# Lambda convolution on one core: the query matmuls from 32-row tiles to 64-row tiles, and the TensorE loop written out over four pairs

## The chip, the core and the metric

One core of a Trainium2 chip runs the whole kernel. The metric is the device time of one execution in microseconds (us). TensorE (PE) does the matmuls, VectorE (DVE), ScalarE (ACT) and GpSimd (POOL) the element-wise work, and SyncE (SP) issues the transfers.

## The reference, cut to what matters

```python
x_norm  = group_norm(x)                         # x is (32, 128, 32, 32), read as b, n=1024, d=128
keys    = softmax(x_norm @ Wk.T, axis=1)        # k_dim = 16
values  = bn(x_norm @ Wv.T)                     # v = 32
queries = bn(x_norm @ Wq.T)                     # h = 4 heads of 16
content_lambda   = einsum('bmk,bmv->bkv', keys, values)
position_lambdas = einsum('nmk,bmv->bnkv', E, values)
out = x + einsum('bknh,bkv->bhvn', queries, content_lambda) \
        + einsum('bknh,bnkv->bhvn', queries, position_lambdas)
```

Nearly all of the arithmetic is in `position_lambdas`: for each of the 1024 positions n, a contraction over m = 1024 of E with the values of all 32 images.

## The kernel before

A tile is 8 positions (`TN`) times 16 key channels, 128 rows. Two tiles make a pair, and there are 64 pairs (`PAIRS`), four to a block (`PPB`), 16 blocks (`BLOCKS`).

**Products.** For a pair, the position lambdas are a 2 by 2 block product, done as 7 products (`NP`, a Strassen form) instead of 8. A product is 12 matmuls (4 slices of m, each as hi*hi, lo*hi and hi*lo of operands that are split in two fp32r parts), 128 rows by 512 columns, line 1109; so there are 84 a pair. DVE adds the sums out of PSUM (`ps_a`) into `pos`, with `content` added: `evacuate_head` (L784), `evacuate_u2`, `u3`, `c21` (L789), `c22` (L801), `c11` (L806) and `c12` (L814). `bank_a` is used again by product 3 after `evacuate_u2` has read it. ACT and DVE make the fp32r parts of E for the next pair (`split_hi` L562, `split_lo` L702); POOL makes the sums of E blocks (L453 to L464) and `q_diag` (L468), which spreads the queries of a tile on a diagonal over the 8 positions.

**Query.** `query(p)` contracts `pos` with `q_diag` over the 128 rows (n, k). For each of 2 tiles and 8 groups g it takes 4 blocks a, each 32 columns of `pos` against 32 columns of `q_diag`; block a goes to output partitions 32a to 32a+31. That is 64 matmuls a pair in plain fp32; the profile counts each as two, 128 a pair and 8192 in all (L1125). All outputs of a pair lie in the first 512 columns of `ps_b`. DVE adds them to `res`, the part of x that is already loaded, in one instruction over 128 partitions and 512 elements (`add_out`, L834). In the last pair alone it is four instructions of 32 partitions, so that each quarter can be stored at once.

**Order.** On PE: product 0 of pair p, then `query(p-1)`, then products 1 to 6. Pair 2 is written out, pairs 3 to 63 are a hardware loop with one pair in its body (L1164), 61 passes. On DVE within a pair: `evacuate_c12` of the pair before, `split_lo` 6, `evacuate_head`, `split_lo` 0 of the next pair, `add_out(p-1)`, `evacuate_u2`, `split_lo` 1 and 2, `evacuate_u3`, `c22`, and so on. `query(p)` waits for all of pair p's evacuations, for `q_diag`, and for `add_out(p-1)`, which frees `ps_b`. POOL's `q_diag` of the next pair waits for the query. The other engines' loops have four pairs in their bodies already. SP stores a block of `res` once its last `add_out` is counted in `res_added`.

Lines of other phases that are referred to: L1050 (content lambdas, 64-row output tiles, 128 columns), L1058 (sums, 128 rows, one column) and L1066 (spread of the content, 128 rows, 256 columns), all plain fp32 as the query is.

Of the kernel before, what the change touches and what calls it, by code (L numbers as in the profile page):

```python
# [5 lines left out]
def lambda_conv_kernel(nc: bass.Bass, x, Wq, Wk, Wv, E, gamma_v, beta_v, gamma_q, beta_q, out):  # L6
# [21 lines left out]
    ALU = mybir.AluOpType  # L28
# [3 lines left out]
    P = 128  # L32
# [6 lines left out]
    V = Wv.shape[0]  # L39
    A = P // V  # L40
    G = B // A
# [4 lines left out]
    TN = P // KD  # L46
    TILES = N // TN
    PAIRS = TILES // 2
    HALF = P // 2
    BANK = 512  # L50
# [3 lines left out]
    PPB = 4  # L54
    BLOCKS = PAIRS // PPB
# [12 lines left out]
    def sb(name, shape, dt=f32, stack=ctx):  # L68
        return stack.enter_context(nc.sbuf_tensor(name, shape, dt))

    with ctx:
# [61 lines left out]
        res = sb("res", [P, G * NH, 2 * BN])  # L133
# [27 lines left out]
        ps_b = ctx.enter_context(nc.psum_tensor("ps_b", [P, 2, BV], f32))  # L161
# [47 lines left out]
        def sem(name):  # L209
            return ctx.enter_context(nc.semaphore(name))  # L210
# [65 lines left out]
        res_added = sem("res_added")  # L276
# [376 lines left out]
        def _(dve):  # L653
# [171 lines left out]
            def add_out(p, new_block, each=False):  # L825

                if new_block:
                    dve.wait_ge(res_loaded, (p // PPB) * (16 * A) + 16 * A)
                dve.wait_ge(queried, p + 1)
                r = res[:, :, bass.ds((p % (2 * PPB)) * (2 * TN), 2 * TN)].rearrange("v f (t n) -> v f t n", t=2)  # L830
                s = ps_b[:, 0, 0:BANK].rearrange("v (t f n) -> v f t n", t=2, n=TN)
                for a in range(A if each else 1):
                    rows = slice(a * V, (a + 1) * V) if each else slice(0, P)
                    nc.vector.tensor_tensor(r[rows], s[rows], r[rows], ALU.add).then_inc(res_added, 1)  # L834

            def lam_scale():
                dve.wait_ge(lam_summed, 1)
# [36 lines left out]
            for j in range(J):  # L874
                ins = nc.vector.bn_aggr(v_mv[:, j], v_stats[:, j].rearrange("p a s -> p (a s)"))
# [58 lines left out]
            for n in range(3, NP - 1):  # L934
                split_lo(2, n, 0)
            add_out(0, new_block=True)

            def pair(p, i, second, last):
                if not second:
                    evacuate_c12(p - 1)  # L940
                split_lo(p, 6, i % 2)
                evacuate_head(p)
                if not last:
                    split_lo(p + 1, 0, (i + 1) % 2)
                add_out(p - 1, new_block=(i == 1))
                evacuate_u2(p)
                if not last:
                    split_lo(p + 1, 1, (i + 1) % 2)
                    split_lo(p + 1, 2, (i + 1) % 2)
                evacuate_u3(p)  # L950
                evacuate_c22(p)
                if not last:
                    split_lo(p + 1, 3, (i + 1) % 2)
                evacuate_c11(p)
                if not last:
                    split_lo(p + 1, 4, (i + 1) % 2)
                evacuate_c21(p)
                if not last:
                    split_lo(p + 1, 5, (i + 1) % 2)
# [6 lines left out]
            for i in range(PPB):  # L966
                pair((BLOCKS - 1) * PPB + i, i, False, i == PPB - 1)
            evacuate_c12(PAIRS - 1)
            add_out(PAIRS - 1, new_block=False, each=True)

        @block.tensor
        def _(pe):
# [107 lines left out]
            def plain_sums(p, j, passes, last=False):  # L1080
                half, slots_of = j // MJ, FIRST_SLOTS[p]
                for at, (tile, col, bank) in enumerate(((1, 1, bank_d), (1, 0, bank_c), (0, 0, bank_a), (0, 1, bank_b))):
                    hi = v_hi[:, (0, 4)[half] + col, j % MJ]
                    if j < MJ and col == 1:
                        lo = v_hi[:, B12_LO_SLOT, j]
                    else:
                        lo = b_lo[:, j, col * BC:(col + 1) * BC]
                    slot = slots_of[2 * half + tile]
                    if p == 1 and j == 0:
                        pe.wait_ge(evacuated, (4, 5, 6, 7)[at])  # L1090
                    for n, (e, v) in enumerate(((e_hi, hi), (e_lo, hi), (e_hi, lo))):
                        if n in passes:
                            ins = nc.tensor.matmul(bank, e[:, slot, j % MJ].rearrange("p n k -> p (n k)"), v,  # L1093
                                                   start=(j == 0 and n == 0), stop=(j == J - 1 and n == 2),
                                                   skip_group_check=True)
                    if last:
                        ins.then_inc(first_summed, 1)
                return ins

            def product(p, i, first):  # L1100

                pe.wait_ge(e_lo_ready, p * NP + i + 1)
                pe.wait_ge(evacuated, p * NP + EVACUATED_BEFORE[i])
                if first and i in (1, 2, 3, 5):
                    pe.wait_ge(t_lo_ready, {1: 1, 2: 2, 3: 3, 5: 4}[i])
                hi, lo = value_hi(i), value_lo(i)
                for j in range(MJ):
                    for n, (e, v) in enumerate(((e_hi, hi), (e_lo, hi), (e_hi, lo))):
                        ins = nc.tensor.matmul(BANK_OF[i], e[:, i, j].rearrange("p n k -> p (n k)"), v[:, j],  # L1109
                                               start=(STARTS[i] and j == 0 and n == 0),  # L1110
                                               stop=(STOPS[i] and j == MJ - 1 and n == 2), skip_group_check=True)
                ins.then_inc(product_done, 1)

            def query(p, first=False):

                pe.wait_ge(evacuated, p * NP + NP)
                pe.wait_ge(q_diag_ready, p * 2 + 2)
                if not first:
                    pe.wait_ge(res_added, p)
                for t in range(2):  # L1120
                    for g in range(G):
                        for a in range(A):
                            cols = slice((g * A + a) * V, (g * A + a + 1) * V)
                            to = ps_b[a * V:(a + 1) * V, 0, (t * G + g) * V:(t * G + g + 1) * V]
                            ins = nc.tensor.matmul(to, pos[:, t, cols], q_diag[:, t, cols], start=True, stop=True)  # L1125
                ins.then_inc(queried, 1)

# [8 lines left out]
            for j in range(MJ):  # L1136
                ins = plain_sums(0, j, (2,))
# [10 lines left out]
            for j in range(MJ):  # L1148
                ins = plain_sums(1, j, (0, 1, 2))
            ins.then_inc(half_done, 1)  # L1150
            average_queries()
            for j in range(MJ, J - 1):
                plain_sums(1, j, (0, 1, 2))
            query(0, first=True)
            plain_sums(1, J - 1, (0, 1, 2), last=True)

            def pair(p, first=False):
                product(p, 0, first)
                query(p - 1)
                for i in range(1, NP):  # L1160
                    product(p, i, first)

            pair(2, first=True)
            with pe.Fori(3, PAIRS) as p:  # L1164
                pair(p)
            query(PAIRS - 1)

# [21 lines left out]
```

## Time and profile before

| | |
|---|---|
| median of 3 runs | 1472.26 us (1472.16 to 1472.43) |
| the profiled execution, its time | 1472.43 us |
| its span | 1470.7 us |
| mean granted TensorE clock | 0.992 |
| PE busy | 1426.4 us (97%) |
| DVE busy | 887.2 us (60%) |
| POOL busy | 672.7 us (46%) |
| ACT busy | 419.6 us (29%) |

The span runs from the first to the last instruction of the profiled execution; its time is 1.7 us longer. Busy time of PE counts overlapping matmuls once. PE is the matmul and PEld the weight load that goes ahead of it.

### The profile page before, as it was taken

To read this page: it belongs to the slowest core of one execution; us is meant where nothing else is said; L and a number is where in the kernel's file an instruction comes from. 1 tells how busy PE (TensorE), PEld (TensorE's weight loads), DVE (VectorE), ACT (ScalarE), POOL (GpSimd) and SP (SyncE) were. 2 spreads that over 40 slices of the span, in tenths; PEclk is the share of its full clock that TensorE was granted. 3 is DMA by queue.
4 is the path that set the end of the run, shared out by engine and by line. 5 is a ranking of instruction groups with operands and counts; after the bars stand their busy time and mean duration, and the time that the engine had idled before them with its cause. 6 is when DMAs were issued, how large, how long until landed. Compare 5 with 4: busy or idle time off the path is not lost.

```text
span 1470.7 us, 36060 instructions
## 1 busy us (share of the span) xinstructions
PE 1426.4 (97%) x14539; PEld 1188.5 (81%) x14539; DVE 887.2 (60%) x1246; ACT 419.6 (29%) x721; POOL 672.7 (46%) x487
## 2 busy tenths in 40 slices
PE   6988799999999999999999999999999999999997
PEld 6987678888888888888888888888888888888885
DVE  7999865555555555555555555655556555555553
ACT  4774322222222222222222222222222222222220
POOL 6662454444544445443454434544355444544441
PEclk9998999999999999999999999999999999999999
DMA  8746222526234443416243343516263243425221
GB/s 288 283 169 85 60 66 57 93 64 121 64 88 69 93 93 76 93 45 121 64 104 67 78 93 90 96 37 113 64 117 68 66 91 93 93 59 91 64 57 29
DMA packets 338456, 134.62 MB, mean 92 GB/s; under 512 B 202640, under 2 KB 333824, under 8 KB 337920
## 3 DMA queue, kind: packets, MB, share of 16 engines
q1 hardware_dynamic: 338432, 134.31, 40.9%
q8 instruction: 14, 0.23, 0.1%
q14 instruction: 10, 0.08, 0.0%
HBM read 109.12 MB, written 25.17 MB: 91 GB/s over the span
## 4 chain that ended last, share of the span: by engine, by line
PE 93%; DVE 4%; POOL 1%; issue 1%; DMA 0%; ACT 0%; DVEq 0%; SPq 0%; POOLq 0%
PE ps_a L1109 81%; PE ps_b L1125 5%; PE ps_b L1001 4%; PE ps_a L991 2%; PE ps_a L1093 1%; DVE bn L672 1%; POOL q_diag L468 0%; DVE q_stats L697 0%; DVE v_nat L894 0%; DMA x_main<-in_x 0%; POOL s_buf L453 0%; POOL keys L428 0%; DVE pos L822 0%; DVE lam_diag L843 0%; DVE b_lo L712 0%
## 5 line engine op out<-in xcount | busy, mean ns | idle before, releaser
L1109 PE MATMUL ps_a<-v_hi,e_hi 128*128 128x512 f32 x1736 | 682.4, 393 | 6.7 <-DVE pos L822 6.7
L1109 PE MATMUL ps_a<-v_hi,e_lo 128*128 128x512 f32 x1736 | 676.9, 390 | 0.0
L1109 PEld LDWEIGHTS ps_a<-v_hi,e_hi 128*128 128x128 f32 x1736 | 326.3, 188 | 75.9 <-issue 7.1
L1109 PE MATMUL ps_a<-b_lo,e_hi 128*128 128x512 f32 x992 | 386.7, 390 | 0.0
L1109 PEld LDWEIGHTS ps_a<-v_hi,e_lo 128*128 128x128 f32 x1736 | 326.6, 188 | 65.9
L562 ACT ACTIVATE e_hi<-e_nat 128x512 fp32r<-128x512 f32 x310 | 196.2, 633 | 595.7 <-PE ps_a L1109 589.1
L468 POOL TENSOR_TENSOR q_diag<-qn,row_mask 128x1024 f32<-128x1024 f32 x128 | 253.4, 2002 | 156.2 <-PE ps_b L1125 154.9
L464 POOL TENSOR_TENSOR e_nat<-e_nat,s_buf 128x512 f32<-128x512 f32 x62 | 81.0, 1306 | 525.8 <-DVE e_lo L702 525.8
L789 DVE TENSOR_TENSOR pos<-ps_a,content 128x512 f32<-128x512 f32 x186 | 128.6, 692 | 302.3 <-PE ps_a L1109 302.3
L702 DVE TENSOR_TENSOR e_lo<-e_nat,e_hi 128x512 fp32r<-128x512 f32 x310 | 294.4, 950 | 1.6 <-ACT e_hi L562 1.2
L1109 PE MATMUL ps_a<-t_lo,e_hi 128*128 128x512 f32 x744 | 289.8, 390 | 0.0
L1109 PEld LDWEIGHTS ps_a<-b_lo,e_hi 128*128 128x128 f32 x992 | 186.8, 188 | 38.8
L562 ACT ACTIVATE e_hi<-s_buf 128x512 fp32r<-128x512 f32 x124 | 78.4, 633 | 347.4 <-PE ps_a L1109 343.4
L702 DVE TENSOR_TENSOR e_lo<-s_buf,e_hi 128x512 fp32r<-128x512 f32 x124 | 104.6, 844 | 108.6 <-ACT e_hi L562 108.5
L1109 PEld LDWEIGHTS ps_a<-t_lo,e_hi 128*128 128x128 f32 x744 | 139.7, 188 | 29.8
L455 POOL TENSOR_TENSOR s_buf<-s_buf,e_nat 128x512 f32<-128x512 f32 x62 | 100.6, 1623 | 4.8
L1125 PEld LDWEIGHTS ps_b<-q_diag,pos 128*32 128x32 f32 x8192 | 75.9, 109 | 25.6 <-issue 24.4
L1125 PE MATMUL ps_b<-q_diag,pos 128*32 128x32 f32 x8192 | 83.0, 198 | 2.7 <-POOL q_diag L468 1.9
L453 POOL TENSOR_TENSOR s_buf<-e_nat 128x512 f32<-128x512 f32 x62 | 82.8, 1336 | 0.0
L457 POOL TENSOR_TENSOR e_nat<-e_nat 128x512 f32<-128x512 f32 x62 | 81.2, 1310 | 0.0
L814 DVE TENSOR_TENSOR pos<-ps_a,pos 128x512 f32<-128x512 f32 x62 | 42.9, 692 | 54.7 <-PE ps_a L1109 54.7
L806 DVE TENSOR_TENSOR pos<-ps_a,head 128x512 f32<-128x512 f32 x62 | 42.9, 692 | 45.5 <-PE ps_a L1109 45.5
(124 smaller groups left out, 869.2 us busy)
## 6 DMA issues: line engine op xcount, KB each, us to landing
e_nat<-in_L_conv_E SPq DMA_DIRECT2D x128, 512.0 KB, 4.8
res<-in_x SPq DMA_DIRECT2D x64, 256.0 KB, 6.7
out_dram<-res SPq DMA_DIRECT2D x64, 256.0 KB, 4.6
x_main<-in_x SPq DMA_DIRECT2D x24, 512.0 KB, 4.5
q_dram<-q_nat SPq DMA_DIRECT2D x4, 2048.0 KB, 7.6
q_blk<-q_dram SPq DMA_DIRECT2D x32, 256.0 KB, 5.3
x_more<-in_x SPq DMA_DIRECT2D x8, 512.0 KB, 8.6
gam_q<-in_L_conv_gamma_q SPq DMA_DIRECT2D x8, 0.1 KB, 7.8
```

The source lines that it names most:

```text
L453: pool.tensor_tensor(s_buf[:, 0], e_block(slot, 1, 0), e_block(slot, 1, 1), ALU.add).then_inc(s_ready, 1)
L455: pool.tensor_tensor(s_buf[:, 1], s_buf[:, 0], e_block(slot, 0, 0), ALU.subtract).then_inc(s_ready, 1)
L457: pool.tensor_tensor(a21, e_block(slot, 0, 0), a21, ALU.subtract).then_inc(s_ready, 1)
L464: pool.tensor_tensor(a12, a12, s_buf[:, 1], ALU.subtract).then_inc(s_ready, 1)
L468: pool.tensor_tensor(q_diag[:, slot].rearrange("p (q n) -> p q n", n=TN), qn[:, slot].unsqueeze(2).to_broadcast([P, BH, TN]), row_mask[:]. ...
L562: nc.scalar.activation(e_hi[:, i], e_source(i, slot), ACT.Copy).then_inc(e_hi_ready, 1)
L702: nc.vector.tensor_tensor(e_lo[:, i], e_source(i, slot), e_hi[:, i].bitcast(f32), ALU.subtract).then_inc(e_lo_ready, 1)
L789: nc.vector.tensor_tensor(to, bank_a, content[:, cols], ALU.add).then_inc(evacuated, 1)
L806: nc.vector.tensor_tensor(pos[:, 0, left], bank_c, head[:], ALU.add).then_inc(evacuated, 1)
L1001: ins = nc.tensor.matmul(ps_b[:, i % 2, j * P:j * P + PC], x_t[:, i % 2, j * C:(j + 1) * C], w_cols[:], start=True, stop=True)
L1109: ins = nc.tensor.matmul(BANK_OF[i], e[:, i, j].rearrange("p n k -> p (n k)"), v[:, j], start=(STARTS[i] and j == 0 and n == 0), stop=(STO ...
L1125: ins = nc.tensor.matmul(to, pos[:, t, cols], q_diag[:, t, cols], start=True, stop=True)
```

## The change

Three edits. `query` issues 32 matmuls a pair instead of 64: two neighbouring blocks a are taken together, 64 columns of `pos` against 64 columns of `q_diag`, into 64 output partitions and 64 output columns. Half of each output, the products of one block with the other's queries, isn't used. The output of a pair takes twice the columns, 512 for each tile, so 1024 in place of 512. `add_out` therefore reads the used part of each block a by itself, four instructions over 32 partitions and 512 elements each, in all pairs; the count in `res_added` stays as it was. On PE, pairs 2 and 3 are written out, and the loop has four pairs in its body and 15 passes.

```diff
@@ add_out
-                r = res[:, :, bass.ds((p % (2 * PPB)) * (2 * TN), 2 * TN)].rearrange("v f (t n) -> v f t n", t=2)
-                s = ps_b[:, 0, 0:BANK].rearrange("v (t f n) -> v f t n", t=2, n=TN)
-                for a in range(A if each else 1):
-                    rows = slice(a * V, (a + 1) * V) if each else slice(0, P)
-                    nc.vector.tensor_tensor(r[rows], s[rows], r[rows], ALU.add).then_inc(res_added, 1)
+                for a in range(A):
+                    rows = slice(a * V, (a + 1) * V)
+                    r = res[rows, :, bass.ds((p % (2 * PPB)) * (2 * TN), 2 * TN)].rearrange("v f (t n) -> v f t n", t=2)
+                    s = ps_b[rows, 0].rearrange("v (t a f n) -> v a f t n", t=2, a=2, n=TN)[:, a % 2]
+                    ins = nc.vector.tensor_tensor(r, s, r, ALU.add)
+                    if each:
+                        ins.then_inc(res_added, 1)
+                if not each:
+                    ins.then_inc(res_added, 1)
@@ query
-                        for a in range(A):
-                            cols = slice((g * A + a) * V, (g * A + a + 1) * V)
-                            to = ps_b[a * V:(a + 1) * V, 0, (t * G + g) * V:(t * G + g + 1) * V]
+                        for half in range(2):
+                            cols = slice(g * P + half * HALF, g * P + (half + 1) * HALF)
+                            to = ps_b[half * HALF:(half + 1) * HALF, 0, t * BANK:(t + 1) * BANK].rearrange(
+                                "v (a g f) -> v g a f", a=2, g=G)[:, g]
                             ins = nc.tensor.matmul(to, pos[:, t, cols], q_diag[:, t, cols], start=True, stop=True)
@@ the loop of TensorE
-            pair(2, first=True)
-            with pe.Fori(3, PAIRS) as p:
-                pair(p)
+            for i in range(2, PPB):
+                pair(i, first=(i == 2))
+            with pe.Fori(1, BLOCKS) as blk:
+                for i in range(PPB):
+                    pair(blk * PPB + i)
             query(PAIRS - 1)
```

## Rows read from the trace of the kernel before

**Rows 1.** The page: the chain that ended last, by line.

```profile
PE ps_a L1109 81%; PE ps_b L1125 5%; PE ps_b L1001 4%; PE ps_a L991 2%; PE ps_a L1093 1%; DVE bn L672 1%; POOL q_diag L468 0%; DVE q_stats L697 0%; DVE v_nat L894 0%; DMA x_main<-in_x 0%; POOL s_buf L453 0%; POOL keys L428 0%; DVE pos L822 0%; DVE lam_diag L843 0%; DVE b_lo L712 0%
```

**Rows 2.** Chain piece by piece, two pairs: start us, us, what.

```profile
787.01 19.27 PE ps_a L1109 x84
806.28 1.23 PE ps_b L1125 x82
807.50 19.26 PE ps_a L1109 x84
826.76 1.23 PE ps_b L1125 x82
```

**Rows 3.** Timeline around one query: start us, us, engine, line, what, count [idle before].

```profile
805.66 0.39 PE L1109 MATMUL ps_a<-v_hi,e_lo 128*128 128x512 f32 x1
...
805.89 0.39 PE L1109 MATMUL ps_a<-b_lo,e_hi 128*128 128x512 f32 x1
...
806.21 1.19 PEld L1125 LDWEIGHTS ps_b<-q_diag,pos 128*32 128x32 f32 x128 [0.35 <-issue]
806.21 1.30 PE L1125 MATMUL ps_b<-q_diag,pos 128*32 128x32 f32 x128
...
807.48 0.47 PE L1109 MATMUL ps_a<-v_hi,e_hi 128*128 128x512 f32 x1
...
807.79 0.39 PE L1109 MATMUL ps_a<-v_hi,e_lo 128*128 128x512 f32 x1
```

**Rows 4.** Groups by line: count | busy us, mean ns of one | idle before.

```profile
L1125 PE MATMUL ps_b<-q_diag,pos 128*32 128x32 f32 x8192 | 83.0, 198 | 2.7 <-POOL q_diag L468 1.9 <-DVE pos L814 0.8
L1050 PEld LDWEIGHTS ps_b<-v_nat,keys 128*64 128x64 f32 x128 | 7.0, 137 | 0.4 <-issue 0.4
L1058 PE MATMUL ps_b<-ones,exp_sum 128*128 128x1 f32 x8 | 1.1, 253 | 0.0
L1066 PE MATMUL ps_b<-lam_diag,same_k 128*128 128x256 f32 x8 | 1.9, 379 | 0.0
```

**Rows 5.** PE's timeline in two earlier stretches, with the other fp32 matmuls.

```profile
124.08 7.21 PE L1050 MATMUL ps_b<-v_nat,keys 128*64 128x128 f32 x128
131.22 1.05 PE L1058 MATMUL ps_b<-ones,exp_sum 128*128 128x1 f32 x8
...
145.48 1.89 PE L1066 MATMUL ps_b<-lam_diag,same_k 128*128 128x256 f32 x8
```

**Rows 6.** Line 1050 by itself: duration of one, min/median/max.

```profile
L1050 PE MATMUL ps_b<-v_nat,keys x128: 272/272/324, 124.1 to 131.0; 128*64 128x128 f32 x128
```

**Rows 7.** Timeline of DVE and POOL, the same pair.

```profile
806.32 0.69 DVE L784 TENSOR_TENSOR head<-ps_a,content 128x512 f32<-128x512 f32 x1 [0.57 <-PE ps_a L1109]
806.98 0.69 DVE L702 TENSOR_TENSOR e_lo<-e_nat,e_hi 128x512 fp32r<-128x512 f32 x1
807.71 0.69 DVE L834 TENSOR_TENSOR res<-ps_b,res 128x512 f32 x1
810.48 0.69 DVE L789 TENSOR_TENSOR pos<-ps_a,content 128x512 f32<-128x512 f32 x1 [2.08 <-PE ps_a L1109]
...
807.67 3.91 POOL L468 TENSOR_TENSOR q_diag<-qn,row_mask 128x1024 f32<-128x1024 f32 x2 [2.48 <-PE ps_b L1125]
820.18 1.30 POOL L464 TENSOR_TENSOR e_nat<-e_nat,s_buf 128x512 f32<-128x512 f32 x1 [8.59 <-DVE e_lo L702]
```

**Rows 8.** PE's timeline: the first matmul of product 3 in that pair.

```profile
813.00 0.39 PE L1109 MATMUL ps_a<-v_hi,e_hi 128*128 128x512 f32 x1
```

**Rows 9.** Timeline of the end of the kernel.

```profile
1461.71 2.84 DVE L834 TENSOR_TENSOR res<-ps_b,res 32x512 f32<-32x512 f32 x4 [1.39 <-PE ps_b L1125]
1462.42 4.02 SPq L314 DMA_DIRECT2D out_dram<-res  x4
```

**Rows 10.** PE's timeline, the first query and the wait behind it.

```profile
175.01 1.29 PE L1125 MATMUL ps_b<-q_diag,pos 128*32 128x32 f32 x128 [1.87 <-POOL q_diag L468]
...
185.93 0.77 PE L1109 MATMUL ps_a<-v_hi,e_hi 128*128 128x512 f32 x1 [6.68 <-DVE pos L822]
```

**Rows 11.** Line 1164, the loop's own instructions on PE's queue.

```profile
L1164 PEldq COMPARE_BRANCH  x61: 76/208/235, 225.5 to 1455.5; - x61
```

**Rows 12.** PE's timeline where the first pass meets the second.

```profile
229.21 0.39 PE L1109 MATMUL ps_a<-b_lo,e_hi 128*128 128x512 f32 x1
229.44 0.39 PE L1109 MATMUL ps_a<-v_hi,e_hi 128*128 128x512 f32 x1
...
232.25 1.30 PE L1125 MATMUL ps_b<-q_diag,pos 128*32 128x32 f32 x128
```

**Rows 13.** The page: DMA queues (packets, MB, share) and landings (KB each, us).

```profile
q8 instruction: 14, 0.23, 0.1%
...
gam_q<-in_L_conv_gamma_q SPq DMA_DIRECT2D x8, 0.1 KB, 7.8
w_rows<-in_L_conv_Wv SPq DMA_DIRECT2D x1, 16.0 KB, 3.0
```

## The prediction, made before the changed kernel ran

> **What bounds the kernel now.** First the chain that ended last: line 1109, the products, holds 81% of it and line 1125, the query, 5% [rows 1]. Piece by piece the chain repeats one pattern: 84 product matmuls in 19.3 us, then the query in 1.23 us, 20.5 us a pair, with nothing between [rows 2]. So PE is the bound from about 190 us to the end, and a query's time is paid in full in each pair; DVE, POOL and ACT count only if they become late. The timeline around a query shows what it costs [rows 3]: product matmuls start every 0.23 us (805.66, 805.89), the query's 128 start at 806.21 and end at 807.51, and the products go on at 807.48 and 807.79. From 805.89 to 807.79 is 1.90 us, of which two starts at 0.227 would be 0.45: a query costs 1.45 us net, 0.1 us of it at the entry and 0.2 at the exit.
>
> **The query matmuls, removed and added.** Out go 128 matmuls of 32 columns a pair, in come 64 of 64 columns. What counts is how many run at once. Before, the query's extent of 1.30 us less one duration (0.20) is 1.10 us for 128 starts, 8.6 ns from start to start [rows 3, 4]. Four of them have different output partitions, so I read them as one wave of four: 32 waves of 34.5 ns. The other tile shape in the trace is line 1050, the very shape of the change in its outputs (64 rows, loads of 64 columns), with 128 moving columns: 7.21 us less 0.27, over 64 waves of two, is 108 ns a wave [rows 5, 6]. Line 1066 (full tile, 256 columns) takes (1.89 - 0.38)/7 = 216 ns a start [rows 4, 5]. Twice the columns, twice the time, with two tiles at once no slower than one: about 0.84 ns a column whatever the tile's height. So the tiles' gain is the number of them side by side; the change halves that number and doubles the columns of each. The unused half of the output is paid for.
>
> The new shape (loads of 64, 64 moving columns) isn't in the trace. Lower bound: the moving columns alone set the wave. From 108 ns at 128 columns, 64 columns less at 0.84 gives 54.7 ns. Upper bound: the load sets it. Line 1058 moves one column, so its (1.05 - 0.25)/7 = 114 ns is a load of 128 columns [rows 4, 5]; on a straight line from the query's 34.5 ns (load of 32) to that 114 ns, a load of 64 is 61 ns. In the query each load is as wide as its matmul, unlike line 1050, so it sits near the load line; I take 59.5 ns. 32 waves times (59.5 - 34.5) is 0.80 us a pair (bounds 0.65 and 0.85). Entry and exit stay.
>
> Of the 64 queries, query 0 has cover: behind it PE waits 6.68 us for DVE's evacuations [rows 10], so 0.8 us more there only shortens that wait (without the cover it would cost its 0.80). The last query is at the end of the chain and counts. 63 x 0.80 = **+50.4 us** (41 to 54).
>
> Here the Trainium skill speaks for the change: "TensorEngine Tiling (Array Packing)", Instruction Overhead, holds that a matmul has some 60 cycles of overhead and that one column costs as much as 60. By that, 64 columns would cost about what 32 do and half the matmuls would save half the query. The 8.6 ns between starts above does not look like such a floor for each matmul. What it would give is the second rival below.
>
> **add_out, four instructions for one.** Each is 0.69 us now, and the last pair already has the new form, four over 32 partitions in 2.84 us, 0.71 each [rows 7, 9]. So DVE gets 2.1 us a pair, 60% busy in the table to about 67% ((887 + 63 x 2.1)/1523). Place: the query's end moves from 807.51 to 808.31, the adds run from 808.51 to 811.35 instead of ending at 808.40. Queued behind them is `evacuate_u2`, which now starts at 810.48 after 2.08 us of idling and would be free to start at 811.28: it is late by 0.07 us. PE needs it for product 3, now at 813.00, then 813.80 [rows 8]; it would be done at 812.04, 1.76 us ahead. Cost nothing, and the cover is that idle time and then these 1.76 us. If the cover were gone each further us would cost up to 61 us. I see no row for reading a 32-partition form in mid-kernel beside POOL's `q_diag`, but today's add runs wholly beside it (807.71 in 807.67 to 811.58) at 0.69; 0.69 to 0.71 are the bounds. `ps_b` is needed by the next query only a pair later. In the last pair the four adds are there already: nothing new. SP's stores wait for `res_added`, some 3 us later once a block of 82 us: covered. POOL's `q_diag` starts with the query's end, 0.8 us later, and POOL then idles 8.59 us [rows 7]; ACT follows the products. After query 0, one add becomes four on a busy DVE, while POOL and ACT set the next split: 0 to 2 us, I take 0.
>
> **The loop of PE.** 61 branches become 15. A branch takes 208 ns on PE's queue [rows 11], but the first is at 225.5 while the matmul of the next pass it leads to starts at 229.44 (12 matmuls ahead of the query), 0.23 us after the one before it [rows 12]. The queue runs 3.9 us ahead, and the branch costs no matmul time. Gain 0 (at most 46 x 0.2 = 9 us if it were exposed, which these rows exclude). On the other side the body grows from 424 loads and matmuls to 4 x 296 = 1184. Queue q8 brought code in 14 packets, 0.23 MB, 16 KB each [rows 13]. If the larger body must be brought in again in each pass, 14 jumps back each wait for a packet: a 16 KB transfer landed in 3.0 us, under the 3.9 us of lead, so 0; the slowest small one took 7.8 us [rows 13], 3.9 beyond it, 55 us in all. I take 0 and keep the other end.
>
> The skill warns of this ("Runtime: NRT & Kernel Launch", Instruction fetch mechanics: a taken branch to code that is not in the engine's small window forces a fetch first). No row here has such a jump; by that rule alone, the sum would still be the one of the 3.0 us landing, unless the fetch is slow.
>
> **Sum.** 1472.43 (the profiled execution: span 1470.7 and 1.7 around it) + 50.4 = 1522.8. It stands 0.17 above the median of the runs: **1522.6 us**.
>
> **Rivals.**
> 1. A floor for each matmul: the 8.6 ns a start are a cost of issuing, not of columns. Then 64 starts take 0.55 us and each pair gains 0.55: 1472.3 - 63 x 0.55 = 1437.6. For it: nothing in the query itself tells a floor from columns. Against: 32 columns at 0.84 are 27 ns a wave of four, 6.7 a start, so columns explain most of the 8.6; and at 64 columns two side by side need 27 ns a start, three times the floor. It decides only if a 64-column wave stays below 34.5 ns. Chance 0.06.
> 2. Loads of 64 don't run side by side. Line 1050 can't tell, its wave of 108 could hide two loads one after the other. Then a wave is some 110 ns: 32 x 75 = 2.4 us a pair, 1624. Against: four loads of 32 fit in 34.5 ns now. Chance 0.03.
> 3. The adds stall PE: together above 4.5 us, or u2 late by over 1.8. For it: `split_lo` can be slow beside POOL; against: adds from PSUM were 0.69 throughout. 1 us too much gives 1522 + 61. Chance 0.04.
> 4. Code comes late at the jumps, on top of my forecast: 1523 to 1578. Chance 0.09.
> 5. The loop hides a gain that offsets the query, within 0.2% of now: 0.02.
>
> My forecast has 0.76, its own range 1512 to 1530 (the wave's bounds, the 2 us behind query 0, and 2 to 4 us for small shifts). For the range of 8 in 10 I add the near part of rivals 3 and 4: 1510 to 1542. About 3 us (0.2%) is what a measurement here can tell from no change: faster 0.06, same 0.02, slower 0.92.
>
> **What would show it.** The group of line 1125 with 4096 matmuls of 64x64; the query's piece in the timeline 2.1 us long in place of 1.30 (0.75 if rival 1 holds, over 3.5 if rival 2); the product pieces still 19.3 us; pairs 21.3 us apart; line 834 with 256 instructions of about 0.7 us and `evacuate_u2` without idle time before it. PE idle ahead of product 3 would be rival 3, PE idle once in four pairs and more q8 packets rival 4. I am wrong if the wave is not set by columns and loads, or if those stalls appear.

## The result

The changed kernel took 1521.9 us (median of 4 runs, 1521.68 to 1522.36), against 1472.21 us before: a ratio of 1.0339 over all executions that were timed, 95% interval 1.0326 to 1.0352. It is 49.7 us slower; 50.4 were forecast.

### The profile page after: what moved, and what is told of

It reads as the page before. It is cut to its first block, busy times and chain, and to the rows that moved or that the text cites. A ratio compares the mean times of both kernels' runs of the same rounds, so it can differ in the third digit from the quotient of the medians.

```text
span 1520.6 us, 28079 instructions
## 1 busy us (share of the span) xinstructions
PE 1477.4 (97%) x10443; PEld 1238.4 (81%) x10443; DVE 1014.1 (67%) x1435; ACT 419.4 (28%) x721; POOL 673.8 (44%) x487
## 4 chain that ended last, share of the span: by engine, by line
PE 94%; DVE 3%; POOL 1%; issue 1%; DMA 0%; ACT 0%; DVEq 0%; SPq 0%; POOLq 0%
PE ps_a L1113 79%; PE ps_b L1130 8%; PE ps_b L1005 4%; PE ps_a L995 2%; PE ps_a L1097 1%; POOL q_diag L468 0%; DVE q_stats L697 0%; DVE v_nat L898 0%; DMA x_main<-in_x 0%; DVE bn L672 0%; POOL s_buf L453 0%; POOL keys L428 0%; DVE pos L822 0%; DVE lam_diag L847 0%; DVE b_lo L712 0%
## 5 line engine op out<-in xcount | busy, mean ns | idle before, releaser
L1113 PE MATMUL ps_a<-v_hi,e_hi 128*128 128x512 f32 x1736 | 683.1, 394 | 5.9 <-DVE pos L822 5.9
L1113 PE MATMUL ps_a<-v_hi,e_lo 128*128 128x512 f32 x1736 | 676.9, 390 | 0.0
L1113 PEld LDWEIGHTS ps_a<-v_hi,e_hi 128*128 128x128 f32 x1736 | 326.4, 188 | 76.4 <-issue 6.3
L1113 PE MATMUL ps_a<-b_lo,e_hi 128*128 128x512 f32 x992 | 386.8, 390 | 0.0
L1113 PEld LDWEIGHTS ps_a<-v_hi,e_lo 128*128 128x128 f32 x1736 | 326.6, 188 | 66.1
L1113 PE MATMUL ps_a<-t_lo,e_hi 128*128 128x512 f32 x744 | 290.2, 390 | 0.0
L1113 PEld LDWEIGHTS ps_a<-b_lo,e_hi 128*128 128x128 f32 x992 | 186.8, 188 | 38.8
L834 DVE TENSOR_TENSOR res<-ps_b,res 32x512 f32 (+1 forms) x256 | 175.9, 687 | 56.5 <-PE ps_b L1130 53.9
L1113 PEld LDWEIGHTS ps_a<-t_lo,e_hi 128*128 128x128 f32 x744 | 139.7, 188 | 29.3
L1130 PEld LDWEIGHTS ps_b<-q_diag,pos 128*64 128x64 f32 x4096 | 124.9, 138 | 25.6 <-issue 24.4
L1130 PE MATMUL ps_b<-q_diag,pos 128*64 128x64 f32 x4096 | 133.7, 224 | 2.7 <-POOL q_diag L468 1.9
```

The source lines that it names most:

```text
L834: ins = nc.vector.tensor_tensor(r, s, r, ALU.add)
```

## The profile after

Lines of the kernel have moved a little: L1109 is now L1113, the query's L1125 is L1130. In the runs further down the products are L1109 to L1116, the query L1125 to L1133 and the loop's branch on TensorE's queue L1165 to L1170.

The page of the changed kernel: engines, code queue, chain, and the groups of the query and of the adds.

```profile
PE 1477.4 (97%) x10443; PEld 1238.4 (81%) x10443; DVE 1014.1 (67%) x1435; ACT 419.4 (28%) x721; POOL 673.8 (44%) x487
...
q8 instruction: 17, 0.28, 0.1%
...
PE ps_a L1113 79%; PE ps_b L1130 8%; PE ps_b L1005 4%; PE ps_a L995 2%; PE ps_a L1097 1%; POOL q_diag L468 0%; DVE q_stats L697 0%; DVE v_nat L898 0%; DMA x_main<-in_x 0%; DVE bn L672 0%; POOL s_buf L453 0%; POOL keys L428 0%; DVE pos L822 0%; DVE lam_diag L847 0%; DVE b_lo L712 0%
...
L834 DVE TENSOR_TENSOR res<-ps_b,res 32x512 f32 (+1 forms) x256 | 175.9, 687 | 56.5 <-PE ps_b L1130 53.9
...
L1130 PE MATMUL ps_b<-q_diag,pos 128*64 128x64 f32 x4096 | 133.7, 224 | 2.7 <-POOL q_diag L468 1.9
```

The query's share of the chain went from 5% [rows 1] to 8%, its busy time from 83.0 us [rows 4] to 133.7, a rise of 50.7 with half the matmuls. The chain piece by piece shows the whole of it:

```profile
830.52 2.02 PE ps_b L1130 x64
832.54 19.26 PE ps_a L1113 x84
851.80 2.02 PE ps_b L1130 x64
853.82 19.26 PE ps_a L1113 x84
```

The products' piece is as it was, 19.26 us [rows 2]; the query's is 2.02 us in place of 1.23. A pair takes 21.28 us where it took 20.49 to 20.50. The timeline of that pair, PE, then DVE, then PE's product 3:

```profile
830.13 0.39 PE L1113 MATMUL ps_a<-b_lo,e_hi 128*128 128x512 f32 x1
830.45 2.08 PE L1130 MATMUL ps_b<-q_diag,pos 128*64 128x64 f32 x64
832.47 0.50 PE L1113 MATMUL ps_a<-v_hi,e_hi 128*128 128x512 f32 x1
832.80 0.39 PE L1113 MATMUL ps_a<-v_hi,e_lo 128*128 128x512 f32 x1
...
830.56 0.69 DVE L784 TENSOR_TENSOR head<-ps_a,content 128x512 f32<-128x512 f32 x1 [0.57 <-PE ps_a L1113]
831.22 0.69 DVE L702 TENSOR_TENSOR e_lo<-e_nat,e_hi 128x512 fp32r<-128x512 f32 x1
832.75 2.79 DVE L834 TENSOR_TENSOR res<-ps_b,res 32x512 f32 x4 [0.84 <-PE ps_b L1130]
835.57 0.69 DVE L789 TENSOR_TENSOR pos<-ps_a,content 128x512 f32<-128x512 f32 x1
...
838.04 0.39 PE L1113 MATMUL ps_a<-v_hi,e_hi 128*128 128x512 f32 x1
```

A wave of two tiles is (2.08 - 0.22)/32 = 58 ns, against 34.5 for a wave of four before. On DVE the four adds fill the time in which it idled, `evacuate_u2` follows with no idle time before it, and it is done at 836.26, 1.78 us ahead of product 3 at 838.04.

The ends of the span, where the rest would hide:

```profile
175.44 2.08 PE L1130 MATMUL ps_b<-q_diag,pos 128*64 128x64 f32 x64 [1.88 <-POOL q_diag L468]
...
186.38 0.77 PE L1113 MATMUL ps_a<-v_hi,e_hi 128*128 128x512 f32 x1 [5.91 <-DVE pos L822]
...
1509.54 2.09 PE L1130 MATMUL ps_b<-q_diag,pos 128*64 128x64 f32 x64 [0.78 <-DVE pos L814]
...
1511.67 2.84 DVE L834 TENSOR_TENSOR res<-ps_b,res 32x512 f32<-32x512 f32 x4 [2.19 <-PE ps_b L1130]
```

Query 0 was 0.8 us longer and the wait behind it shorter by that, 5.91 in place of 6.68 us [rows 10]. From query 0 to the last query: 1334.1 us, against 1285.4 before (175.01 [rows 10] to 1460.38 us), 48.7 more; 0.8 for the last query itself, and 0.4 that had arisen before query 0. Together 49.9, the difference of the spans.

## The experiments

Each time stands beside the kernel before on the same chip in the same runs: 1473.18 us for e1, e2, e3 and e8, 1472.52 for e4 to e7, 1472.36 for e9 to e12. The kernels of e4 to e7 ran once each, so their times have no interval.

### The parts one by one

**e1: only the loop.**

```diff
-            pair(2, first=True)
-            with pe.Fori(3, PAIRS) as p:
-                pair(p)
+            for i in range(2, PPB):
+                pair(i, first=(i == 2))
+            with pe.Fori(1, BLOCKS) as blk:
+                for i in range(PPB):
+                    pair(blk * PPB + i)
```

> The kernel before with only TensorE's loop written out over four pairs (15 passes, 4 x 424 loads and matmuls in the body, more than the 4 x 296 of the changed kernel). If the query's columns are the whole cost, this is the time of before: 1472.2 us, within 0.5. If code that is brought in late at the 14 jumps back takes part in the cost, it is slower, by 14 times what the fetch exceeds the 3.9 us of lead (a 7.8 us landing: +55 us), and queue q8 shows packets all along the run. If branches were exposed before, it is faster, by up to 46 x 0.2 = 9 us.

Measured: 1547.72 us, the median of four executions that lie further apart than elsewhere (1542.53 to 1551.22), 74.5 us slower; ratio 1.0494 (1.0475 to 1.0513), that of the medians alone 1.0506. The largest surprise of the study: the loop by itself costs more than the whole change. The code queue on the page of e1:

```profile
q8 instruction: 147, 2.41, 0.7%
```

The loop's branch by itself, min/median/max:

```profile
L1165 PEldq COMPARE_BRANCH  x15: 83/3687/3821, 307.9 to 1534.3; - x15
```

PE's waits in e1:

```profile
PE ps_a L1109 <- issue: 47.2, 15, 3.9
```

PE's timeline behind the first jump:

```profile
314.67 1.30 PE L1125 MATMUL ps_b<-q_diag,pos 128*32 128x32 f32 x128
315.91 0.48 PE L1109 MATMUL ps_a<-v_hi,e_hi 128*128 128x512 f32 x1
319.98 0.48 PE L1109 MATMUL ps_a<-v_hi,e_lo 128*128 128x512 f32 x1 [3.59 <-issue]
320.25 0.63 PE L1109 MATMUL ps_a<-t_lo,e_hi 128*128 128x512 f32 x1
```

The stretch behind that stop and the one behind the second, busy time by engine; the granted clock is the third number from the end:

```profile
320.10:323.50 3.40, 3.40 (x9) 2.67 (x9) 0.00 (x0) 0.00 (x0) 0.00 (x0) 0.51 0.03 7
```

```profile
408.00:411.00 3.00, 3.00 (x15) 2.46 (x14) 0.85 (x2) 0.63 (x1) 0.00 (x0) 1.00 0.00 1
```

**e2: only the four adds**, from the old layout of the output.

```diff
-                    nc.vector.tensor_tensor(r[rows], s[rows], r[rows], ALU.add).then_inc(res_added, 1)
+                for a in range(A):
+                    rows = slice(a * V, (a + 1) * V)
...
+                    s = ps_b[rows, 0, 0:BANK].rearrange("v (t f n) -> v f t n", t=2, n=TN)
+                    ins = nc.vector.tensor_tensor(r, s, r, ALU.add)
```

> The kernel before with only add_out cut into four instructions of 32 partitions, read from the old layout of the query's output. If the query's columns are the whole cost, this is the time of before, 1472.2 us, or up to 1 us more for the add behind query 0 on a busy DVE; the adds then end about 0.1 us after the sums of product 1 are ready (2.79 us of adds against 2.08 + 0.69 us of room). If the 2.1 us more of DVE work a pair take part in the cost, it is slower by a good part of 49.7 us.

Measured: 1474.56 us, ratio 1.0010 (1.0000 to 1.0019), 1.4 us. Nothing in the pairs, but TensorE waits twice around query 1, behind the first adds, in e2's timeline of DVE and PE:

```profile
188.79 2.78 DVE L834 TENSOR_TENSOR res<-ps_b,res 32x512 f32<-32x512 f32 x4
191.61 1.57 DVE L702 TENSOR_TENSOR e_lo<-e_nat,e_hi 128x512 fp32r<-128x512 f32 x1
...
191.72 1.29 PE L1129 MATMUL ps_b<-q_diag,pos 128*32 128x32 f32 x128 [0.67 <-DVE res L834]
194.00 0.47 PE L1113 MATMUL ps_a<-v_hi,e_hi 128*128 128x512 f32 x1 [0.99 <-DVE e_lo L702]
```

It is the place that the prediction named and priced at 0 to 2 us. The net cost is about 0.8 us: from the matmul behind query 0 to the one behind query 1 e2 takes 186.61 to 194.00 us, the kernel before 185.93 to 192.49; the waits add up to more, but the clock rose earlier in e2's execution. The second wait is put down to the split, which ended at 193.18; `evacuate_head`, which comes behind it and which product 1 also waits for, ended at 193.90, just before TensorE went on. In the changed kernel neither wait is left: TensorE is still at the lower clock when query 1 starts at 191.77 us, and that query lasts until 194.13, by when `evacuate_head` is done too (193.64).

**e3: the changed kernel with the loop of one pair** (the diff of e1 the other way round).

> The changed kernel with the loop of one pair put back. If the loop costs and gives nothing, 1521.9 us, within 0.5. If the longer body costs something, this is faster than the changed kernel by that; if it gives something, slower.

Measured: 1522.14 us, ratio 1.0332 (1.0315 to 1.0349), the changed kernel's within the intervals. The loop costs the changed kernel nothing that can be measured, though it costs the kernel before 74.5 us. Query and adds make the whole difference.

### When a loop's code stays

A body of the changed kernel has 4 x 296 = 1184 loads and matmuls, e1's 4 x 424 = 1696. Four runs ask whether that is it.

**e12: the kernel before, three pairs in the body (1272).**

```diff
-            with pe.Fori(3, PAIRS) as p:
-                pair(p)
+            with pe.Fori(1, 21) as three:
+                for i in range(3):
+                    pair(three * 3 + (i + 1))
```

> The kernel before with three pairs in the loop's body (20 passes, 3 x 424 = 1272 loads and matmuls). If e1 lost its 75 us because its body is too long to stay, not because the loop was written out as such, this body (near the changed kernel's 1184) stays: q8 silent after the first pass, branches of 0.2 us, the time of before within 0.1%. If the writing out itself costs, some 19 x 5.3 = 100 us more.

Measured: 1473.15 us, ratio 1.0005 (0.9996 to 1.0015).

**e11: the changed kernel, five pairs in the body (1480)**, the same edit with 12 passes of five.

> The changed kernel with five pairs in the loop's body (12 passes, 5 x 296 = 1480 loads and matmuls) in place of four (1184, no code brought in again). If the room for code ends between 1480 and 1696, q8 stays silent after the first pass and the time is the changed kernel's. If it ends between 1184 and 1480, q8 runs on all along with 6 packets or more a pass; the time is then between no change and 11 x 5.3 = 58 us more, as the loop's beginning happens to lie.

Measured: 1522.05 us, ratio 1.0339 (1.0321 to 1.0356), the changed kernel's time. The branches of e12 and then of e11:

```profile
L1165 PEldq COMPARE_BRANCH  x20: 76/208/246, 288.3 to 1456.4; - x20
```

```profile
L1170 PEldq COMPARE_BRANCH  x12: 76/207/238, 333.8 to 1504.2; - x12
```

Both bodies stay: q8 brings 19 packets in e12 and 18 in e11. So in this kernel the room for PE's code ends between 1480 and 1696 loads and matmuls (its waits and register instructions aren't counted), and it is the length of the body that makes the difference, not the writing out.

**e8: the kernel before, eight pairs in the body (3392).**

```diff
-            pair(2, first=True)
-            with pe.Fori(3, PAIRS) as p:
-                pair(p)
+            for i in range(2, 8):
+                pair(i, first=(i == 2))
+            with pe.Fori(1, PAIRS // 8) as blk:
+                for i in range(8):
+                    pair(blk * 8 + i)
```

> The kernel before with TensorE's loop over eight pairs (pairs 2 to 7 written out, then 7 passes; 8 x 424 = 3392 loads and matmuls in the body, 13 packets of code at 16 KB if 256 of them fill one). It asks from what body on code has to be brought in again. If all code stays once it is there, q8 is silent after the first pass. If the room is limited, q8 runs through the whole kernel, some 13 packets a pass; then either the fetch stays under the 3.9 us of lead (time of before, 1472.2, within 1 us) or each of the 6 jumps stops TensorE (a 7.8 us landing: +23 us).

Measured: 1475.01 us, ratio 1.0012 (1.0002 to 1.0021). Twice e1's body and hardly any loss, 1.8 us, though code comes in all along. The code queue of e8, and its branch:

```profile
q8 instruction: 131, 2.15, 0.6%
```

```profile
L1165 PEldq COMPARE_BRANCH  x7: 83/3683/3827, 472.3 to 1458.1; - x7
```

**e10: e1's body and passes, but four more pairs written out ahead of it.**

```diff
-            for i in range(2, PPB):
+            for i in range(2, 8):
                 pair(i, first=(i == 2))
-            with pe.Fori(1, BLOCKS) as blk:
+            with pe.Fori(2, BLOCKS) as blk:
```

> The run e1 with four more pairs written out ahead of the loop (14 passes): the same body of 1696 loads and matmuls, the same code brought in again in each pass, but the loop begins elsewhere in its block of code, where e8's did. If where the loop begins decides (a query right behind the jump eats up one block before the next has landed), TensorE doesn't stop, as in e8: 1473 to 1476. If each jump with such a body costs 4 us and the slow clock behind it, as in e1, it is 13 times 5.3 = 69 us slower than before. If e8 was only saved by having fewer jumps, the same.

Measured: 1474.66 us, ratio 1.0016 (1.0006 to 1.0026). The code queue of e10, its branch, PE's timeline behind its second jump, and the busy time from 191.6 us to the last branch (PE's first):

```profile
q8 instruction: 145, 2.38, 0.7%
```

```profile
L1165 PEldq COMPARE_BRANCH  x14: 83/3394/3818, 389.6 to 1456.7; - x14
```

```profile
478.89 1.30 PE L1125 MATMUL ps_b<-q_diag,pos 128*32 128x32 f32 x128
480.13 0.48 PE L1109 MATMUL ps_a<-v_hi,e_hi 128*128 128x512 f32 x1
480.45 0.40 PE L1109 MATMUL ps_a<-v_hi,e_lo 128*128 128x512 f32 x1
```

```profile
191.60:1456.00 1264.40, 1264.10 (x13112) 1039.96 (x13105) 716.57 (x921) 317.19 (x549) 572.07 (x367) 1.00 0.38 82
```

The same body, 145 packets, each of the 13 jumps back about as long as in e1 (3.3 to 3.8 us), and TensorE doesn't stop: it is busy for 1264.1 of 1264.4 us. Having code brought in again therefore isn't the cost by itself; where the loop lies in the code decides, 2 us or 75. The 2 us are spread over the pairs, which take 20.53 us on average in e8 and 20.52 in e10, against 20.50 before.

What e1's stops wait for can be read from the times of the packets on q8. In the stop shown above, from 316.39 to 319.98 us, this queue brought one packet:

```profile
q8 instruction: 1, 0.02, 2.2%
```

It started at 317.47 us and had landed at 318.70; TensorE went on 1.28 us later. It is the same in all 14 stops: one packet lands in each, and TensorE goes on 1.1 to 1.5 us after it, always at the second product matmul behind the query. So the stops end with the arrival of code. The packet starts only around the time when TensorE has run out of work, from 0.1 us before the stop begins to 1.5 us after. What I make of that: the query's 256 loads and matmuls are used up in about a microsecond, about as many as a packet of code holds (an estimate: before, 14 packets for a body of 424 and the 1607 matmuls outside the loop with as many loads, 3638/14 = 260; and a pass takes 16 packets in e8 and 9 in e1, 7 for the 1696 more, 242 each), and in e1 the end of such a packet falls right behind the query that follows a jump. What sets the time at which a packet is asked for is not shown.

### What sets a wave

**e4: load 64, move 32.** Only one block's 32 query columns are moved; the other half of the used output is left out, and what is written lies in one run of columns instead of two.

```diff
-                            ins = nc.tensor.matmul(to, pos[:, t, cols], q_diag[:, t, cols], start=True, stop=True)
+                            some = slice(g * P + half * HALF, g * P + half * HALF + V)
...
+                            ins = nc.tensor.matmul(to, pos[:, t, cols], q_diag[:, t, some], start=True, stop=True)
```

> The changed kernel with only the first 32 of the 64 query columns moved in each query matmul (half of the used output is left out; the adds read the first half of the bank instead, as many elements): load of 64, 32 moving columns, 64 matmuls a pair. A floor for each matmul (8.6 ns a start): 0.55 us for the 64 starts. Moving columns alone: about 28 to 34 ns a wave, 1.0 us. The load sets the wave: it stays at about 58 ns, 1.86 us first to last start, and the whole kernel stays near 1520.

Measured: 1520.55 us, 1.4 less than the changed kernel. Half the moving columns are worth next to nothing, and so is writing the output in one run.

**e5: load 32, move 64, four tiles side by side.**

```diff
-                        for half in range(2):
+                        for a in range(A):
+                            cols = slice((g * A + a) * V, (g * A + a + 1) * V)
+                            both = slice(g * P + (a // 2) * HALF, g * P + (a // 2 + 1) * HALF)
...
+                            ins = nc.tensor.matmul(to, pos[:, t, cols], q_diag[:, t, both], start=True, stop=True)
```

> The changed kernel with each 32-column block of pos by itself against the 64 query columns: four tiles side by side, load of 32, 64 moving columns, 128 matmuls a pair. If the load alone sets the wave, about 34 ns as in the kernel before, 1.1 us a query, 1472 us in all. If the moving columns set it as well, 55 to 58 ns a wave of four, 1.8 us a query, and a time within 5 us of the changed kernel's 1521.9. With a floor of 8.6 ns for each matmul, 1.1 us.

Measured: 1577.16 us, outside what was expected. With 128 query matmuls a pair, its body is e1's 1696 again, and so is its trouble: 147 packets on q8, PE waiting 35.0 us in 14 stops, one behind each jump back. Hence:

**e9: e5 with the loop of one pair.**

> The run e5 (load of 32, 64 moving columns, four tiles side by side) with the loop of one pair, so that no code is brought in again: what the 64 moving columns cost by themselves. e5's query took 1.775 us from first to last start, against 1.10 before and 1.863 in the changed kernel. If its extra 55 us over the changed kernel were all late code, this one takes 63 x (1.775 - 1.10) = 42 us more than before, ratio 1.029 (1514 to 1517). If a wave of four tiles with 64 columns costs more than its span shows, it stays near 1577.

Measured: 1516.07 us, ratio 1.0296 (1.0279 to 1.0313), as expected. One query in e4 and then in e9:

```profile
850.75 2.06 PE L1130 MATMUL ps_b<-q_diag,pos 128*64 128x32 f32 x64
```

```profile
848.32 1.99 PE L1131 MATMUL ps_b<-q_diag,pos 128*32 128x64 f32 x128
```

With one duration taken off (0.22), a wave is 57.5 ns for loads of 64 with 32 columns, 55 ns for loads of 32 with 64 columns, 58 ns where both are 64 and 34.5 where both are 32. The wider of the two sets the wave, and they overlap almost wholly. What sets the 34.5 ns themselves isn't settled: 32 columns at 0.84 ns are 27 ns.

### How much DVE time is covered

**e6 and e7: two and four more additions ahead of `add_out`.**

```diff
                 dve.wait_ge(queried, p + 1)
+                for a in range(0 if each else 2):      # 4 in e7
+                    rows = slice(a * V, (a + 1) * V)
+                    nc.vector.tensor_tensor(ps_b[rows, 1, 0:BANK], ps_b[rows, 0, 0:BANK], content[rows, 0:BANK], ALU.add)
```

> The changed kernel with two more additions of 32 partitions and 512 elements ahead of add_out's four in each pair but the last (out of PSUM, into a bank that nothing else uses by then). DVE then has 1.4 us more between the query and the reading of product 1's sums, against the 1.76 us by which these are ahead of product 3. If that margin is real cover: time unchanged, 1521.9, within 2 us. If DVE is already on the path: +1.4 us a pair, +85 us.

Measured: 1523.02 us, about a microsecond more. A pair takes 21.28 us as in the changed kernel, so 1.40 us of DVE work a pair, 85 us in all, are covered. The microsecond arises behind query 0: query 1 starts 17.55 us after it, in the changed kernel 16.33.

> The same with four more additions, 2.8 us a pair. The margin of 1.76 us is then overrun by 1.0 us, plus what a semaphore takes: TensorE stops ahead of product 3 by 1.0 to 1.3 us in each of 61 pairs, +63 to +80 us, 1585 to 1602. If the margin is larger than I read it: no change. If DVE is already on the path: +170 us.

Measured: 1599.34 us, 77.4 more than the changed kernel. The timeline of e7, DVE and PE:

```profile
826.79 2.84 DVE L832 TENSOR_TENSOR ps_b<-ps_b,content 32x512 f32<-32x512 f32 x4 [0.67 <-PE ps_b L1133]
829.64 2.79 DVE L837 TENSOR_TENSOR res<-ps_b,res 32x512 f32 x4
832.46 0.69 DVE L789 TENSOR_TENSOR pos<-ps_a,content 128x512 f32<-128x512 f32 x1
...
832.02 0.39 PE L1116 MATMUL ps_a<-t_lo,e_hi 128*128 128x512 f32 x1
833.30 0.47 PE L1116 MATMUL ps_a<-v_hi,e_hi 128*128 128x512 f32 x1 [0.89 <-DVE pos L789]
```

`evacuate_u2` ends at 833.15 and product 3 starts 0.15 us later, where it would have started at 832.25. The stop is 1.05 us of each pair, 1.2 us with what the restart takes (pairs of 22.46 us).

## Why the prediction was right, and where a step missed

- **The tiles' gain is their number side by side.** Right: two at once take 58 ns a wave, four at once took 34.5. e4 and e9 separate load and columns, and the number of matmuls sets the time in neither: 64 starts of 32 columns take as long as 64 of 64 (e4), and 128 starts take less than 64 (e9 against the changed kernel). Rival 1 (1437.6) is out by e4, rival 2 (1624) by the wave of 58 ns. Whether a floor of 8.6 ns a start holds in the query before, where it would be just reached, no run here tells.
- **0.80 us a pair.** The pair grew by 0.78 to 0.79. The wave was put at 59.5 ns and is 58; the reason for choosing near the load's bound holds, as e4, whose moving columns are few, keeps 57.5, and e9, whose load is narrow, falls to 55, which is the lower bound of 54.7.
- **63 of 64 queries count.** Right; query 0's wait shrank by what it grew.
- **The four adds cost nothing.** Right in the pairs, by the margin that was read: 1.76 us forecast, 1.78 in the trace, and e6 and e7 lie on its two sides. The step that missed is the add behind query 0, taken as 0: alone it makes PE wait 0.67 and 0.99 us and costs about 0.8 (e2). In the changed kernel no such wait is left, with the clock still low ahead of query 1 and that query longer, so that the sum didn't suffer. That was luck, as the prediction doesn't work it out.
- **The loop costs nothing.** Right for this body, which stays: q8 brings 17 packets, 3 more than before, and the branches stay at 0.2 us. The reasoning for the other end was wrong in its mechanism. I compared one landing with the 3.9 us of lead; the jump in e1 took 3.7 us and was covered as I had it, but the stop comes behind the query, and brings the slow clock with it. Where rival 4 put its other end at 55 us, e1 lost 75. The Trainium skill ("Runtime: NRT & Kernel Launch", Instruction fetch mechanics) holds that a taken branch to code outside a window of two pages makes the engine fetch that code before it goes on. The traces agree where the body is 1696 or more (branches of 3.3 to 3.8 us), and not at 1184 to 1480, where the branches stay at 0.2 us.
- **Columns that cost nothing.** By the Trainium skill ("TensorEngine Tiling (Array Packing)", Instruction Overhead) 32 columns would cost as much as 60. The runs disagree: with the same load of 32, a wave goes from 34.5 ns at 32 columns to 55 at 64 (e9). With a load of 64 the number of columns hardly matters (57.5 and 58), but there the load is at least as wide. This is the first of the rivals; where the prediction's text points to it, it says the second.

No version here beats the kernel before: e12, at 1.0005 (0.9996 to 1.0015), is its equal.

## What to carry to other kernels

Before making small matmuls wider, count what runs side by side: here two matmuls with loads of 64 and 64 columns take 58 ns where four with loads of 32 and 32 columns take 34.5, and half of what the wider ones compute is thrown away. Before writing out a TensorE loop, count the loads and matmuls of its body and look at the code queue: 1480 stayed in this kernel, 1696 did not, and the loss then hangs on where the loop happens to lie. An engine that idles ahead of a wait can take work up to the margin in the timeline; here the margin was read as 1.76 us and measured as 1.78.

## What the runs showed that I had not expected

- The load of the stationary operand and the moving columns cost about the same for each column: from 34.5 ns, widening only the columns to 64 adds 21 ns a wave, only the load 23, both 24. So the larger alone counts.
- A TensorE loop whose code doesn't stay: 131 to 147 packets of code in place of 12 to 19, jumps of 3.3 to 3.8 us in place of 0.2, and between 2 us (e8, e10) and 75 us (e1) lost.
- A stop of 3.6 us in full work was followed by the lower level of the clock (0.51 in 320.1 to 323.5 us of e1), and so were 12 of the 13 stops behind it, so that what was lost is more than the idling: 78.0 us against 47.2 in the profiled execution.
